# FFN and attention in one program: the last two FFN tile steps between the pieces of the first three attention units

### What is the reference?

```python
x = x + graph(ctx, layernorm(x))                 # similarity of heads, top 30% of each row, sigmoid, symmetric
x = x + ffn(layernorm(x))                        # ternary weights, 8-bit activations
x = x + attention(layernorm(x), ctx, ctx)        # 32 query heads, 8 key/value heads, width 16, full softmax
x = x + fp8_mm(layernorm(x), weight)             # scales by the maximum of the whole tensor

def ffn(x):
    gate, up = bitlinear(x, w_gate), bitlinear(x, w_up)        # 512 -> 2048
    return bitlinear(fwht(silu(gate) * up), w_down)            # Walsh-Hadamard over 2048, then 2048 -> 512
```

### Which lines change?

The two blocks become one function, ffn_attention, so the barrier between them goes. Each engine runs FFN tile steps 0 to 17 as before and then goes on to the attention units. What tile steps 18 and 19 did is cut into pieces: on TensorE the down products of tiles 14 and 15, the transposes of the quantised inner tile 15 and those of the normalised tiles stand between the row pieces of units 0, 1 and 2; on VectorE the updates of x stand between the maxima of units 0 and 1; ScalarE does its part of step 18 and the normalisation of tile 15 ahead of the units, and one copy within unit 2; GpSimd has its part of tile 15 in units 1 and 2. The attention's waits now name FFN semaphores where PSUM banks or the query stack (which lies where the gate and up weights are) change hands. The buffer of exponentials lies over FFN buffers, and three buffers of the normalised tile lie in a region that prepare had used.

```diff
-        ffn(nc, stack, mem, base, ps, m)
-        attention(nc, stack, mem, base, ps, m)
+        ffn_attention(nc, stack, mem, base, ps, m)
...
     def steps(step):
-        for i in range(NT + 4):
-            step(i, i < NT, 1 <= i <= NT, 2 <= i < NT + 2, 3 <= i < NT + 3, i >= 4)
+        for i in range(NT + 2):
+            step(i, i < NT, 1 <= i <= NT, 2 <= i, 3 <= i, i >= 4)
...
         @block.scalar
...
+            steps(tile_step)
+            tile_step(NT + 2, False, False, False, True, True)
+            act.wait_ge(nm_ok, NT)
+            act.activation(XN, m["X"][:, NT - 1, :], ACT.Square, bias=NMEAN[:, NT - 1:NT], accum_out=SQ[:, NT - 1:NT])
+            act.drain().then_inc(sq_ok, 1)
+            act.wait_ge(rs_ok, NT)
+            act.activation(XN, m["X"][:, NT - 1, :], ACT.Identity, bias=NBIAS[:, NT - 1:NT],
+                           scale=RSTD[:, NT - 1:NT]).then_inc(n_ok, 1)
...
+                        if n == 11 and u == 2:
+                            act.wait_ge(q_ok, NT - 1)
+                            act.wait_ge(n_ps, NT)
+                            act.activation(XNT, TC.rearrange("p (a b) -> p a b", a=KT), ACT.Copy).then_inc(nt_ok, 1)
...
         @block.tensor
...
+                if n == 0 and u == 2:
+                    pe.wait_ge(x_ok, NT)
...
                 if c == 2:
                     if after(u, 1):
                         pe.wait_ge(mt_ok, u)
+                    else:
+                        pe.wait_ge(yc_ok, 4 * NT)
+                elif u == 0 and c == 0:
+                    pe.wait_ge(in_ok, 4 * NT)
                 elif after(u, 1) or c >= 1:
...
                     if after(w, 1):
                         pe.wait_ge(av_ok, w)
+                    else:
+                        pe.wait_ge(nt_ok, NT)
...
+            def last_tiles(u, c):
+                if u == 0:
+                    if c == 0:
+                        product(NT - 2)
+                    if c in (1, 2, 3, 4):
+                        inner_turned(NT - 1, c - 1)
+                    if c == 3:
+                        normal_turned(NT - 2)
+                elif c == 3:
+                    product(NT - 1)
...
                         if head and j % 2 == 0:
                             rows(u, g, b, 2 * t + j // 2)
+                            if u < 2:
+                                last_tiles(u, 2 * t + j // 2)
...
+                    if u == 2 and t == 1:
+                        normal_turned(NT - 1)
...
         @block.gpsimd
...
+            steps(tile_step)
+            spread(NT - 2)
+            parts(NT - 2)
...
+                if u == 1:
+                    spread(NT - 1)
+                if u == 2:
+                    parts(NT - 1)
...
         @block.vector
...
+            steps(tile_step)
+            inner_scale(NT - 1)
+            v.drain()
...
+                    if (u, c) in ((0, 1), (1, 5)):
+                        x_updated(NT - 2 + u)
```

More of the change, by code:

```diff
@@ L797, in load_stacks, with ffn_attention @@
                          .rearrange("(h r) s -> r h s", r=HD)).then_inc(m["ld"][d], 16)
[L800 removed]
+def ffn_attention(nc, stack, mem, base, ps, m):
     sem = lambda n: stack.enter_context(nc.semaphore(n))
     a = Arena(mem, base)
[L804 to L812 removed]
+    PT = a.take([2 * TB, G, S])
+    early = Arena(mem, base)
+    XS, XQ = early.take([D]), early.take([D])
+    XQT = early.take([2, KT, P], BF16)
+    SG = early.take([2, 512])
+    H0 = early.take([2, IT, P])
+    early = Arena(mem, base + words([TB, G, S], F32))
+    H1 = early.take([IT, P])
+    ZT = early.take([2, 4, P])
+    YC, HQ = early.take([4, 512]), early.take([4, 512])
+    HQT = early.take([IT, P], BF16)
+    assert early.at <= a.at
+    OT = a.take([S])
+    MX = a.take([2, G, TB])
+    MN = a.take([2, P], parts=TB * G)
+    NM = a.take([2, 3, P], BF16, parts=TB * G)
+    NR = a.take([P], parts=TB * G)
+    RC = a.take([TB, G])
+    AV = a.take([TB, G, HD])
+    XC = a.take([S])
+    st, mv = a.take([TB, 6]), a.take([TB, 2])
+    var = a.take([TB])
+    EARLY = 6 * G * HD
+    st2 = a.take([TB, 12])
+    HI, LO = a.take([3, TB]), a.take([3, TB])
+    WA = a.take([4])
+    QP = a.take([2, 3, KT, 2 * P], BF16)
     ONESB, PICK = a.take([P], BF16), a.take([P], BF16)
@@ L830, in steps, with fourth, use, units @@
     def steps(step):
-        for i in range(NT + 4):
-            step(i, i < NT, 1 <= i <= NT, 2 <= i < NT + 2, 3 <= i < NT + 3, i >= 4)
+        for i in range(NT + 2):
+            step(i, i < NT, 1 <= i <= NT, 2 <= i, 3 <= i, i >= 4)
+    spare = m["WDT"].rearrange("p t o -> p (t o)").bitcast(F32)
+    WY, WT, WG, WR = spare[:, 0:2048], spare[:, 2048:4096], kp[:, 0:2048], kp[:, 2048:3072].bitcast(BF16)
+    wo_raw = m["WOT"].rearrange("p k o -> p (k o)")
+    QS, KS, V, ZR, ld = m["QS"], m["KS"], m["V"], m["ZR"], m["ld"]
+    SM = (ps[:, 0:2, :], ps[:, 2:4, :])
+    ST = ps[:, 4:7, :]
+    OUT = ps[:, 7, :]
+    BANKS = ((0, 1, 2) * 5 + (1,))
+    sh_ok = [sem(f"shift_loaded_{n}") for n in range(2)]
+    names = ("row_scores_ps", "maxima_ready", "maxima_transposed_ps",
+             "maxima_transposed", "shift_parts", "scores_in_psum", "exp_ready", "values_used", "out_in_sbuf",
+             "out_transposed_ps", "quotient_ready", "x_updated_t", "value_slot", "variance4", "rstd4")
+    (sm_ps, mx_ok, mt_ps, mt_ok, s_ok, st_ps, e_ok, pv_ok, o_ok, ot_ps, av_ok,
+     add_ok, v_ok, var_ok, rstd_ok) = (sem(n) for n in names)
+    wa_ok, wa_ps, wr_ok, wr_ps = (sem(n) for n in ("fp8_weight_amax", "fp8_weight_amax_in_rows", "fp8_weight_rounded",
+                                                   "fp8_weight_transposed_ps"))
+    def fourth(g, b, head):
+        if head:
+            return [g - 4] if g >= 4 and after(b, 1) else []
+        return range(TB) if g == 2 else []
+    def use(g, c):
+        return (g + (c + 1 if c else 0)) % 2
+    NG = B * KV
+    def units(eng, step):
+        for u in range(NG):
+            step(u, u % KV, u // KV, True, u >= 1, u >= 2, u >= 3)
+        for u in range(NG, NG + 3):
+            step(u, u % KV, B, False, u - 1 < NG, u - 2 < NG, True)
     with nc.Block() as block:
@@ L850, in _, with step @@
                 sp.wait_ge(qd_ok[n], 48 * NT // 4)
+            def step(u, g, b, head, shift, main, quot):
+                if head and g % 2 == 0 and after(b, 1):
+                    sp.wait_ge(st_ps, 32 * (b * 4 + g // 2 - 3))
+                    load_stacks(sp, m, g // 2, b)
+            units(sp, step)
         @block.scalar
@@ L856, in quantise, with tile_step @@
                 act.activation(HQ[:, c, :], YC[:, c, :], ACT.Copy, bias=R32 + LOW, scale=YS[:, k:k + 1]).then_inc(hq_ok, 1)
-            def step(i, inner, sums, trans, quant, down):
+            def tile_step(i, inner, sums, trans, quant, down):
                 if inner:
@@ L900, in _, with step, sums_out @@
             act.wait_ge(c_ok, 1)
-            steps(step)
+            steps(tile_step)
[6 more added lines that the diff above has]
+                           scale=RSTD[:, NT - 1:NT]).then_inc(n_ok, 1)
+            def step(u, g, b, head, shift, main, quot):
+                if main:
+                    if after(u, 4):
+                        act.wait_ge(pv_ok, 4 * (u - 3))
+                    for n in range(16):
+                        act.wait_ge(st_ps, 16 * (u - 2) + n + 1)
+                        act.activation(PT[:, g % 2 * TB + n // G, n % G, :], ST[:, BANKS[n], :], ACT.Exp, scale=HD ** -0.5).then_inc(e_ok, 1)
+                        if n == 11 and u == 2:
+                            act.wait_ge(q_ok, NT - 1)
+                            act.wait_ge(n_ps, NT)
+                            act.activation(XNT, TC.rearrange("p (a b) -> p a b", a=KT), ACT.Copy).then_inc(nt_ok, 1)
+                        if n == 8 and quot:
+                            sums_out(u)
+                elif quot:
+                    sums_out(u)
+            def sums_out(u):
+                act.wait_ge(pv_ok, 4 * (u - 2))
+                if after(u, 4):
+                    act.wait_ge(ot_ps, u - 3)
+                act.activation(OT, OUT, ACT.Copy).then_inc(o_ok, 1)
+            units(act, step)
+            act.wait_ge(wr_ps, 1)
+            act.activation(wo_raw, ps[:, 0:2, :].rearrange("p a b -> p (a b)").bitcast(BF16), ACT.Copy)
         @block.tensor
@@ L913, in sums_turned, with product, inner_turned, normal_turned @@
                 ins.then_inc(zt_ps, 1)
-            def step(i, inner, sums, trans, quant, down):
+            def product(k):
+                pe.wait_ge(ht_ok, 4 * (k + 1))
+                if k == 0:
+                    pe.wait_ge(cs_ok, 1)
+                else:
+                    pe.wait_ge(x_ok, k)
+                pe.matmul(Dn, PICK, CSUM, start=True, stop=False)
+                for q in range(IT):
+                    ins = pe.matmul(Dn, HQT[:, q, :], m["WDT"][:, q, :], start=False, stop=q == IT - 1)
+                ins.then_inc(d_ps, 1)
+            def inner_turned(k, c):
```

(225 more changed lines are left out.)

170 lines of the change are left out of this document (28 added, 142 removed).

### Where does the old version spend its time?

One profiled execution on the slowest core, in us unless ns is written; L12 is line 12 of the kernel. 1 busy time (PEld: TensorE's weight loads), 2 busy tenths in 40 slices (PEclk: granted clock), 3 DMA queues, 4 the chain that ended last, 5 costly groups with the idle time before them and its releaser, 6 DMA issues. The chain is left out here.

```text
span 1020.6 us, 14027 instructions
## 1 busy us (share of the span) xinstructions
PE 813.5 (80%) x4696; PEld 389.0 (38%) x4732; DVE 825.0 (81%) x1265; ACT 681.1 (67%) x1145; POOL 320.5 (31%) x512
## 2 busy tenths in 40 slices
PE   7203166688999999998648999999999999998645
PEld 3002144445666666666411333333233223332222
DVE  5998877499999999999308888889888988897774
ACT  3677758436787877877621777776677667767565
POOL 4442300300333343333332333333333333333223
PEclk9655597699999999999955999999999999999967
DMA  8403140000011011013920222333232322000076
GB/s 299 164 1 123 43 165 1 0 1 1 1 32 32 1 33 31 1 32 59 121 69 1 36 45 41 41 40 40 41 40 41 41 40 40 2 2 2 4 216 111
DMA packets 49528, 51.91 MB, mean 51 GB/s; under 512 B 7600, under 2 KB 38320, under 8 KB 48944
## 3 DMA queue, kind: packets, MB, share of 16 engines
q1 hardware_dynamic: 44080, 46.42, 20.5%
q0 software_dynamic: 5376, 4.59, 2.9%
HBM read 34.34 MB, written 16.25 MB: 50 GB/s over the span
## 5 line engine op out<-in xcount | busy, mean ns | idle before, releaser
L1308 ACT ACTIVATE mem<-ps 128x512 f32<-128x512 f32 x512 | 280.9, 612 | 130.1 <-PE ps L1234 126.9
L1338 DVE TENSOR_REDUCE mem<-ps 128x2 f32<-128x1024 f32 x256 | 305.5, 1222 | 66.5 <-PE ps L1249 61.6
L1234 PE MATMUL ps<-mem 99*128 99x512 bf16 x512 | 181.0, 387 | 4.9 <-ACT mem L1308 2.2
L1249 PE MATMUL ps<-mem 96*128 96x512 bf16 x512 | 161.4, 399 | 24.9 <-DVE mem L1338 14.4
L1263 PE MATMUL ps<-mem 128*32 128x512 f32 x1024 | 136.6, 608 | 0.0
L1234 PEld LDWEIGHTS ps<-mem 99*128 99x128 bf16 x512 | 49.3, 97 | 165.9 <-ACT mem L1308 105.2
L1032 DVE TENSOR_TENSOR mem<-mem 128x1024 f32<-128x1024 f32 x64 | 83.0, 1297 | 0.0
L1031 DVE TENSOR_TENSOR mem<-mem 128x1024 f32<-128x1024 f32 x64 | 77.9, 1217 | 0.2
L1249 PEld LDWEIGHTS ps<-mem 96*128 96x128 bf16 x512 | 46.0, 99 | 79.4 <-DVE mem L1338 35.4
L965 PE MATMUL ps<-mem 128*128 128x128 f32 x512 | 71.7, 283 | 5.5 <-ACT mem L865 5.5
L950 PE MATMUL ps<-mem 128*128 128x512 bf16 x255 | 66.4, 383 | 4.8 <-DVE mem L1088 4.6
(11 more groups left out here) (241 smaller groups left out, 1367.0 us busy)
## 6 DMA issues: line engine op xcount, KB each, us to landing
mem<-q_parts SPq DMA_DIRECT2D x96, 128.0 KB, 4.3
q_parts<-mem SPq DMA_DIRECT2D x24, 256.0 KB, 3.2
mem<-in_x SPq DMA_DIRECT2D x4, 1024.0 KB, 12.6
mem<-in_L_ffn_w_gate SPq DMA_DIRECT2D x4, 1024.0 KB, 14.4
mem<-in_L_ffn_w_up SPq DMA_DIRECT2D x4, 1024.0 KB, 6.7
mem<-in_L_ffn_w_down SPq DMA_DIRECT2D x4, 1024.0 KB, 5.7
out<-mem SPq DMA_DIRECT2D x16, 256.0 KB, 3.5
out<-mem POOLq DMA_DIRECT2D x16, 256.0 KB, 3.7
```

The lines of the kernel that those rows point to most:

```text
L1234: pe.matmul(ST[:, BANKS[n], :], KS[0:ROWS, d, k, t * P:(t + 1) * P], QS[0:ROWS, d, G * k + j, :], start=True, stop=True).then_inc(st_ps, 1)
L1249: ins = pe.matmul(SM[use(g, c)][:, h, :], QS[0:KROWS, d, G * k + 2 * (c % 2) + h, t * P:(t + 1) * P], KS[0:KROWS, d, k, :], start=True, st ...
L1308: act.activation(PT[:, g % 2 * TB + n // G, n % G, :], ST[:, BANKS[n], :], ACT.Exp, scale=HD ** -0.5).then_inc(e_ok, 1)
L1338: v.tensor_reduce(MX[:, g % 2, 2 * (c % 2):2 * (c % 2) + 2, c // 2:c // 2 + 1], SM[use(g, c)], AX.X, ALU.max, negate=True).then_inc(mx_ok, 1)
```

### How fast was the old version?

| | before |
|---|---|
| median of 3 runs | 1022.88 us |
| the profiled execution's own time | 1022.61 us |
| its span in the trace | 1020.6 us |
| TensorE busy (PE) | 813.5 us, 80% of the span |
| VectorE busy (DVE) | 825.0 us, 81% |
| ScalarE busy (ACT) | 681.1 us, 67% |
| GpSimd busy (POOL) | 320.5 us, 31% |
| mean granted clock of TensorE | 0.896 |

### What was predicted before the run?

One thread of work was taken to bound it: FFN finishes its last two tiles before attention begins. Starting 31.7 us earlier, less 11 us taken back, keeps 21 us of 1022.88 us; likeliest 1001 us, range 993 to 1009 us.

### What happened to the run time?

Faster: a run takes 1.7% less time than it did.

The changed kernel took 1006.3 us, the median of 4 runs (1004.22 to 1007.0), against 1023.49 us for the kernel before in the same session (4 runs, 1020.64 to 1024.73). The ratio is 0.9834, with a 95% interval of 0.9814 to 0.9853: about 17 us faster.

A forecast was written before the change was run, and what follows sets the result against it.

The forecast's parts named there:

- the 21 us that it kept: Net gain forecast by unit 2: first maximum about 31.7 us earlier, with 11 us taken back.
- The start: From FFN end to attention's first row maximum, at 535.67 us before: to come some 31.7 us earlier.
- The first two units were to give back 11 us: Work moved in between unit 0's first maximum and unit 2's second, 23.6 us before, was to take back 11 us.
- 7 us on the two down products: Two products among the first units' rows, 3.62 and 5.88 us, each partly under a maximum: about 7 us net.
- 2 us on the updates of x: Two updates of x on VectorE within the first units' stretch: about 2 us by estimate.
- 2 us on the last tile's quantise and transpose steps: These steps in TensorE's queue hold the rows while ScalarE finishes: about 2 us more by estimate.
- from unit 2 on nothing changes: Attention from unit 2 on: units stay at 12.22 us each, so a 21 us earlier start ends 21 us earlier.
- The way to a slower kernel that the forecast named: TensorE stays at half clock in attention: 1.4 us more per unit, 43 us over 30 units, 1044 us; slower: 0.04.
- VectorE paces attention: In the attention units, VectorE was taken as the engine that sets the pace; no size given.

### Why the prediction held in its range, and which step missed

The forecast was 1001 us, with a range of 993 to 1009 us, and the measured time is 1006.3 us against 1023.49 us before. Attention works in units, one for each batch and key/value head, and in each of them VectorE takes eight row maxima. The main cause of the gain is that these maxima no longer wait while the FFN drains: from the last FFN maximum to the first attention maximum it took 33.63 us before and 1.94 us after. Of the 31.7 us gained there 13.9 us went back into the first three units, and 17.8 us are left at the end of unit 2; behind it every unit takes 12.2 us as before. The forecast's own sum, 1022.88 us less the 21 us that it kept, is 1001.9 us, so nearer to 1002 than to the 1001 us that it named.

- **The start, forecast 31.7 us earlier, is 31.7 us earlier.** The step was read from one idle time of VectorE and from what the first unit needs, which is neither of the last two products. This held.
- **Where the gain comes from was not split in the forecast, and it has two parts.** With the barrier alone taken out, and the last two tile steps whole ahead of the first unit, the kernel took 1011.58 us, and the stretch to the end of unit 2 was shorter by 10.0 of the 17.8 us. They are the 9.81 us in which TensorE waited, its last FFN transposes done, for GpSimd's split of the last tile, its store and the barrier. Standing the pieces between the rows is worth the other 7.8 us: the start moves another 21.8 us, of which 13.9 us go back.
- **The first two units were to give back 11 us, and gave back 10.8 us, but the shares were off.** The forecast put 7 us on the two down products, 2 us on the updates of x and 2 us on the last tile's quantise and transpose steps. The first product cost nothing: it ran at full clock while VectorE still had the FFN's scale and the first maximum to do, and the second maximum came 1.97 us behind the first, against 2.35 us before. The second cost 4.86 us: with 16 of its 17 matmuls left out unit 1 fell from 16.47 to 11.61 us (and unit 2, where the forecast had put nothing, by 1.1 us more). The quantise and transpose steps cost 3.8 us, nearly double the forecast: with ScalarE doing them ahead of the normalisation of the tile before, unit 0 fell from 16.72 to 12.95 us. About 2.2 us are left in the two units, where the two updates of x stand. In the trace each of them moves VectorE's next maximum back by 0.95 us, so the forecast's 2 us fit; no run tried them by themselves. That the sum came out so near is luck: the products cost some 2 us less than forecast and the quantise and transpose steps some 2 us more.
- **The step that failed is "from unit 2 on nothing changes".** Unit 2 took 15.05 us instead of 11.93 us, 3.1 us more, and by about that amount the 17.8 us that were kept fall short of the forecast 21 us. The diff says why: ScalarE does the last tile's normalisation ahead of its first Exp, the table of Exp is loaded right there (1.28 us, while TensorE's scores wait for that Exp; before, it fell into idle time at the start of attention), and four transposes of the last tile stand in the middle of unit 2. With one tiny Exp put into the idle time ahead of the last update of x, unit 2 took 12.84 us: 2.2 of the 3.1 us. About 1 us of that is the scores waiting for the first Exp, and the rest came with a half clock that ended sooner: 5.0 us, not 8.4 us, into the unit. The last 0.9 us of the 3.1 us was not taken apart; the four transposes, still there, took 0.70 us of TensorE in that run.
- **The way to a slower kernel that the forecast named did not happen.** TensorE was to stay at half clock for all units. Before the change it read 0.50 through units 0 and 1, after it for 19 of their 33 us; it was back at 1.00 for good at 545 us, in unit 2, against 562 us before, and no unit behind that one was longer. The price of this way was misread as well: the forecast set one spacing of two maxima at half clock (1.71 us) against the mean of a whole steady unit (1.53 us), but the same spacing in a steady unit takes 1.97 us at full clock (583.15 to 585.12 us before), so the 1.4 us per unit is not shown.
- **VectorE paces the first units, not the steady ones.** The forecast said that VectorE paces attention. In unit 0 of the kernel before it does, with eight maxima in 9.43 us without a gap. In a steady unit it waits for TensorE for 1.9 of 12.22 us, and TensorE is busy for 19.86 of 20.00 us. The gain does not hang on this: around the end of the FFN both engines stood idle.

The Trainium skill, on the page "ScalarE: Activation LUTs", section "What ACT_TABLE_LOAD costs", puts a load at about 1283 ns, and the 1.28 us in this trace agree. The Trainium skill, on the same page, section "Step-by-step: what each stage is for", paragraph "Table-load gate — why the first call is slow", says that the compiler places the load right before the activation that needs it, at about 2.7 us with the drain. The place agrees in this trace: the load ends at 537.82 us, and the first Exp begins at 537.84 us. The larger figure does not: from the end of the normalisation at 536.52 us to that Exp it is 1.32 us.

### What carries over to other kernels?

When two stages are joined, ask of each engine's queue what stands ahead of the first piece of the new stage, and whether that piece waits for a third engine: here the cheap transposes, not the big product alone, held the rows, since their operands came from a ScalarE that stood at another tile's normalisation. A function table is better loaded in an idle stretch than where the new stage begins: here that took 2.2 us out of the unit that uses it first. And read the barrier by itself: more than half of the gain here was to be had without any interleaving.

### What did the runs show of the hardware?

The clock of TensorE fell and rose twice within 35 us, and each fall came after thin work. The kernel after, windows of 1 us in which the clock changed (PE, PEld, DVE, ACT, POOL busy; clock, DMA share, GB/s), and before them the matmuls on both sides of a gap:

```profile
505.33 0.60 PE L1115 MATMUL ps<-mem 96*128 96x512 bf16 x2
...
509.25 0.38 PE L1026 MATMUL ps<-mem 128*128 128x128 bf16 x4 [3.33 <-ACT mem L949]
...
510.00:511.00 1.00, 0.07 (x1) 0.00 (x0) 0.90 (x1) 1.00 (x2) 0.00 (x0) 0.91 0.09 27
527.00:528.00 1.00, 1.00 (x4) 0.32 (x3) 0.00 (x0) 0.00 (x0) 0.00 (x0) 0.55 0.00 0
534.00:535.00 1.00, 0.51 (x2) 0.25 (x3) 1.00 (x2) 0.06 (x1) 0.41 (x2) 0.86 0.00 0
544.00:545.00 1.00, 1.00 (x4) 0.38 (x3) 0.26 (x1) 0.49 (x1) 0.00 (x0) 0.52 0.00 0
```

It went from 1.00 to 0.50 (2.4 to 1.2 GHz) at about 511 us, after 3.3 us without a matmul and less than 1 us of matmuls behind that gap; it rose during the last product, at about 528 us, so that the last five or so of 16 matmuls ran at full clock; it fell again at about 535 us, after row pieces with gaps between them, and rose at 545 us. With the last product left out there was no rise in between, and the clock read 0.50 from 520 to 540 us:

```profile
520.00:540.00 20.00, 16.61 (x39) 4.30 (x38) 16.03 (x18) 7.04 (x12) 8.64 (x22) 0.50 0.01 2
```

So in this kernel a change that closes a gap of a microsecond in TensorE's queue went along with an earlier rise of the clock, and the gain came out at double what the gap itself is: with the Exp table loaded early unit 2 lost 2.2 us, of which 1.0 us was the gap.
